# Four-layer graph attention: the fourth pT remainder after the next slot's first mask, three output sums on GpSimd, and one copy less for the last head

**Profile.** How to read it: one execution, slowest core, us unless ns; L and a number is a source line. 1 busy time by engine, 2 the same in 40 slices (tenths; PEclk the granted TensorE clock), 3 DMA queues, 4 the chain that set the end, 5 groups by cost and what they waited for, 6 DMA issues and landing times. The chain is left out here.

```text
span 514.7 us, 7883 instructions; the slowest of 8 cores (514.3 to 514.7 us)
## 1 busy us (share of the span) xinstructions
PE 477.1 (93%) x2808; PEld 387.5 (75%) x2808; DVE 342.5 (67%) x773; ACT 340.6 (66%) x710; POOL 272.7 (53%) x289
## 2 busy tenths in 40 slices
PE   7979889998889999989999999999999999889895
PEld 6657667877668778767988888888788877667684
DVE  4885698679988885875457455453354465988853
ACT  2797858696799985997364554544435445768972
POOL 2676497543965642567754534426344345556460
PEclk9999999999999999999999999999999999999999
DMA  7201101000000000070150000000000020000011
GB/s 201 46 21 43 41 22 22 0 2 1 1 1 0 2 1 0 2 204 2 41 144 0 1 0 2 0 1 0 1 1 1 0 83 1 9 2 2 3 41 42
DMA packets 12727, 12.70 MB, mean 25 GB/s; under 512 B 1680, under 2 KB 11024, under 8 KB 12688
## 3 DMA queue, kind: packets, MB, share of 16 engines
q1 hardware_dynamic: 12688, 12.20, 9.1%
HBM read 11.14 MB, written 1.05 MB: 24 GB/s over the span
## 5 line engine op out<-in xcount | busy, mean ns | idle before, releaser
L577 POOL TENSOR_SCALAR L_probs<-L_probs,L_row_recip 128x512 f32<-128x512 f32 x128 | 87.7, 700 | 92.0 <-DVE L_row_recip L901 91.5
L701 ACT ACTIVATE L_probs<-L_probs,L_row_shift 128x512 f32<-128x512 f32 x128 | 91.6, 717 | 39.4 <-DVE L_row_shift L892 39.4
L908 DVE TENSOR_TENSOR L_pT<-L_pT_ps,L_pT 128x512 fp32r<-128x512 f32 x120 | 79.2, 684 | 12.0 <-ACT L_pT L716 11.0
L1893 POOL TENSOR_TENSOR L_a<-L_a_full,L_a 128x512 fp32r<-128x512 f32 x32 | 41.6, 1302 | 85.5 <-ACT L_a_full L1928 85.5
L892 DVE CUSTOM_DVE_ANT_0 L_probs<-L_scores_ps,L_mask 128x512 f32<-128x512 f32 x128 | 80.8, 685 | 6.8 <-PE L_scores_ps L1163 6.8
L1195 PE MATMUL L_pT_ps<-ident,L_probs 128*128 128x128 f32 x480 | 68.2, 279 | 15.1 <-DVE L_pT L908 12.6
L1195 PEld LDWEIGHTS L_pT_ps<-ident,L_probs 128*128 128x128 f32 x480 | 52.2, 141 | 34.5 <-DVE L_pT L908 17.0
L1219 PE MATMUL L_oT_ps<-L_pT,L_v_sb 128*128 128x512 f32 x248 | 72.6, 414 | 2.5 <-ACT L_oT_part L685 2.5
L716 ACT ACTIVATE L_pT<-L_pT_ps 128x512 fp32r<-128x512 f32 x120 | 67.5, 596 | 2.3 <-PE L_pT_ps L1195 1.8
L1925 ACT ACTIVATE L_a<-L_a_full 128x512 fp32r<-128x512 f32 x32 | 20.2, 632 | 59.9 <-DVE L_a_full L2000 59.8
L1163 PE MATMUL L_scores_ps<-L_kT,L_qT 64*128 64x512 f32 x384 | 54.1, 410 | 4.3 <-DVE L_row_shift L892 1.4
(11 more groups left out here) (177 smaller groups left out, 861.0 us busy)
## 6 DMA issues: line engine op xcount, KB each, us to landing
L_first_stage<-L_qkv SPq DMA_DIRECT2D x6, 256.0 KB, 4.5
L_later_stage<-L_qkv SPq DMA_DIRECT2D x12, 128.0 KB, 3.2
L_w_stage<-L_W_cols SPq DMA_DIRECT2D x2, 512.0 KB, 7.5
L_attn_stage<-L_attn_t SPq DMA_DIRECT2D x4, 256.0 KB, 5.3
L_mix_stage<-L_A_w_t SPq DMA_DIRECT2D x4, 256.0 KB, 5.9
out<-res SPq DMA_DIRECT2D x4, 256.0 KB, 2.5
res<-x SPq DMA_DIRECT2D x4, 128.0 KB, 3.1
adj_sb<-adj SPq DMA_DIRECT2D x2, 256.0 KB, 7.2
```

The source lines that it names most:

```text
L577: nc.gpsimd.tensor_scalar(part, part, row_recip[:, h % 4, q:q + 1], 1.0, ALU.mult, ALU.mult,).then_inc(probs_ready, 1)
L701: nc.scalar.activation(part, part, ACT.Exp, bias=row_shift[:, h % 4, q:q + 1], scale=-1.0, accum_out=row_sum[:, h % 4, q:q + 1],).then_inc ...
L908: nc.vector.tensor_tensor(pT[LO][:, i % RING], pT_bank(h, t), exact(pT[HI][:, i % RING]), ALU.subtract).then_inc(pT_lo, 1)
L1893: nc.gpsimd.tensor_tensor(a_sb[LO][:, t], a_full[:, t], exact(a_sb[HI][:, t]), ALU.subtract).then_inc(tanh_lo, 1)
```

**Old kernel.**

- time, median of 3 runs: 516.58 us
- the profiled execution: its own time, and its span: 516.45 us, 514.7 us
- TensorE matmul busy: 477.1 us (93%)
- VectorE busy: 342.5 us (67%)
- ScalarE busy: 340.6 us (66%)
- GpSimd busy: 272.7 us (53%)
- ScalarE's exponentials idle behind VectorE's masks: 39.4 us, 30 times
- TensorE's transposes idle behind VectorE's remainders: 12.6 us, 23 times
- one mask; one remainder; one rounded half of a tile (means): 685 ns; 684 ns; 596 ns

**Reference program.**

```python
def attention(h, adj, Wq, Wk, Wv, Wo, bo):     # layers 0 and 3; layer 1 adds its own norm and the diagonal to the mask
    q, k, v = split_heads(h @ Wq), split_heads(h @ Wk), split_heads(h @ Wv)
    sim = jnp.einsum('bhid,bhjd->bhij', q, k) * DIM_HEAD ** (-0.5)
    sim = jnp.where(adj[:, None], sim, -jnp.finfo(sim.dtype).max)
    attn = jax.nn.softmax(sim, axis=-1)
    out = jnp.einsum('bhij,bhjd->bhid', attn, v)
    return merge_heads(out) @ Wo + bo

for layer in (L0, L1, L2, L3):
    h = jnp.maximum(_layernorm(x, axis=-1), 0.0)
    x = x + layer(h, adj)
```

**Modification.** Three edits. (1) In slots of the set `CARRIED` VectorE does not take the fourth remainder (t = 3) at the end of the slot but in the next one, behind the first of its four masks. By the program's indices these are slots 3, 6, 9, 10, 12, 14 to 18 and 20 to 22 of layers 0 and 1, and slots 2, 3 and 4 of layer 3: sixteen. (2) The output sums of pairs 1, 3 and 7 of layers 0 and 1 go from VectorE to GpSimd; VectorE keeps their remainders. (3) For the very last head ScalarE no longer copies the rounded half; VectorE reads it from PSUM in the sum, and the sum of the pair's other head is done ahead, on 64 partitions.

```diff
--- before.py
+++ after.py
@@ -163,6 +163,7 @@
     FILL_AT = {SLOT[START[BATCHES - 1]] + 1} if later else set()
     COPY_EARLY = {s for s in H_AT if sources and H_AT[s] == BATCHES}
     H_SLOT = {n: s for s, n in H_AT.items()}
+    CARRIED = {s for s in range(1, LAST - 1) if head_at(s) is not None and head_at(s + 3) is not None}
     KQ_FIRST = {n: s + (1 if sources else 0) for n, s in H_SLOT.items()}
     KQ_AT = [[max(SLOT[j] - 4 + i, KQ_FIRST.get(BATCH_OF[j], 0) + pair_of(j)) for i in range(2)] for j in range(PAIRS_ALL)]
 
@@ -198,6 +199,7 @@
             at = []
         return at + ([("y", Y_AT[s], part) for part in range(2)] if s in Y_AT else [])
 
+    CARRIED = {s for s in CARRIED if not last_chunks(s) and s not in LATE_SCORES and s + 1 not in LATE_SCORES and True}
     PLACED = [(s, c) for s in range(LAST) for c in early_chunks(s) + late_chunks(s) + last_chunks(s)]
     CHUNKS = BEFORE + [c for _, c in PLACED]
     NUMBER = {c: n for n, c in enumerate(CHUNKS)}
@@ -438,6 +440,16 @@
         if j > 0:
 
             engine.wait_ge(oT_lo, j)
+        if at_the_end(2 * j + 1):
+
+            engine.wait_ge(oT_copied, 2 * j + 1)
+            ops.tensor_tensor(oT_sum[0:HEAD], oT_parts[HI][0:HEAD], oT_parts[LO][0:HEAD], ALU.add)
+            for step, at in enumerate(tokens_of(j)):
+
+                engine.wait_ge(oT_copied, 2 * j + 2 + step)
+                ops.tensor_tensor(oT_sum[HEAD:P, at], oT_bank(2 * j + 1)[0:HEAD, at], oT_parts[LO][HEAD:P, at],
+                                  ALU.add).then_inc(oT_summed, 1)
+            return
         for step, at in enumerate(tokens_of(j)):
 
             engine.wait_ge(oT_copied, 2 * j + 2 + step)
@@ -461,6 +473,10 @@
             step = ops.tensor_scalar(normed_x[:, q], res[:, n % BATCHES, q], mean_var[0][:, q, 0:1], 0.0,
                                      ALU.subtract, ALU.max)
         step.then_inc(centred, 1)
+
+    def sum_on_pool(done):
+
+        return bool(later) and done + 1 in START[1:-1]
 
     def pair_done(s, last):
 
@@ -585,6 +601,9 @@
             nc.gpsimd.tensor_tensor(lo, later_staged(n), exact(hi), ALU.subtract).then_inc(later_lo, 1)
 
         def slot(s, follow):
+            shared = pair_done(s, True)
+            if shared is not None and sum_on_pool(shared):
+                output_sum(pool, nc.gpsimd, shared)
             now, ahead, done = head_at(s), head_at(s + 2), pair_done(s, follow is not None and s == LAST - 1)
             if done is not None:
                 output_sum(pool, nc.gpsimd, done)
@@ -681,7 +700,8 @@
             act.wait_ge(oT_done, h + 1)
             own = slice(h % 2 * HEAD, (h % 2 + 1) * HEAD)
             for at in tokens_of(h // 2 if h % 2 else None):
-                nc.scalar.activation(oT_parts[HI][own, at], oT_bank(h)[0:HEAD, at], ACT.Copy)
+                if not at_the_end(h):
+                    nc.scalar.activation(oT_parts[HI][own, at], oT_bank(h)[0:HEAD, at], ACT.Copy)
                 nc.scalar.activation(oT_parts[LO][own, at], oT_bank(h)[HEAD:P, at], ACT.Copy).then_inc(oT_copied, 1)
 
         def output_hi(j):
@@ -914,12 +934,14 @@
             if follow is not None and s == LAST - 1:
                 follow.dve(dve, SUMMED)
                 done = None
-            if done is not None:
+            if done is not None and not sum_on_pool(done):
                 output_sum(dve, nc.vector, done)
             late = s in LATE_SCORES
 
             def next_masks():
                 for n in range(4):
+                    if n == 1 and s - 1 in CARRIED:
+                        pT_rest(head_at(s - 1), RT - 1)
                     if n == 2 and s in H_AT and before:
                         norm_last(H_AT[s])
                     mask_scores(ahead // 2, ahead % 2, n)
@@ -954,7 +976,8 @@
             if norm is not None and own_norm(norm):
                 norm_again(norm)
             pT_rest(head, 2)
-            pT_rest(head, 3)
+            if s not in CARRIED:
+                pT_rest(head, 3)
             if ahead is not None and late:
                 next_masks()
                 for a in range(2):
```

**Estimate beforehand.** The prediction took TensorE as close to full in the attention stages, with every second slot full. Its terms, +1.7 - 0.8 - 1.8 - 0.4 = -1.3 us, gave 515.3 us, in a range of 511.5 to 518.0 us.

**After the run.** New time over old: 0.9974, so close to no change.

The changed kernel takes 515.09 us in the median of its runs, the kernel before, beside it on the same chips, 516.50 us: a ratio of 0.9974, with a 95% interval of 0.9967 to 0.9981, so 1.4 us less. In a few executions of either kernel the cores of one die show a lower granted clock and the time is 550 to 561 us; the ratios leave these out.

What follows compares the result with a forecast made beforehand.

Steps and rivals of the forecast that it cites:

- TensorE sets the time of the full slots: Attention slots without TensorE room: the new wait is lost there; three to five carried remainders cost +1.3 to +2 us.
- a new wait before the second transpose: In the slot after a carried remainder, TensorE's second transpose needs the later fourth remainder and waits 0.3 to 0.5 us.
- Carrying pays a little elsewhere: In slots with TensorE room, wait and earlier mask roughly cancel: 0 to -0.2 us each over eleven, about -0.8 us.
- The three sums: Three slots where VectorE holds back all masks for a 0.69 us output sum: -0.6 us each, -1.8 us.
- the longer sum on GpSimd at no cost: GpSimd takes 1.29 us for the output sum, but only ScalarE's rounding, behind an exponential, waits for it.
- The tail: Last head: each 0.38 us copy of the rounded half disappears; the first is on the last-ending chain, -0.4 us.

**Why the prediction was right, and where a term was mis-sized.**

**The outcome and its main cause.** The prediction was 515.3 us, in a range of 511.5 to 518.0 us; the kernel takes 515.09 us, 1.4 us less than before (ratio 0.9974, 0.9967 to 0.9981). The main cause of the gain is that VectorE no longer holds all masks of three slots behind an output sum. With the three sums on GpSimd as the only edit the kernel took 515.04 us against 516.52 us, and the stretches of its trace (from one slot's first score matmul to the next one's, median of the eight cores) are 1.57 us shorter in all. The shorter tail adds 0.66 us in the traces. The carried remainders (the fourth remainder of a slot taken in the next one), the edit that touches most slots, take 0.63 us back: without them the changed kernel's stretches are shortened by 2.15 us instead of 1.52 us, and it took 514.55 us.

**TensorE sets the time of the full slots: right.** The prediction read from the busy times that every second slot of layer 1 is full, with 7.56 us of TensorE work in 7.56 us. It said that an earlier mask is worth nothing there, and that the later fourth remainder brings a new wait before the second transpose. The traces show just that. In slot 16 the mask came 0.5 us sooner after the scores' start, and TensorE's second transpose began 0.38 us later. The three full slots behind a carried remainder grew by 0.61, 0.44 and 0.33 us, 1.38 us together; 1.3 to 2 us had been forecast. With only those three remainders put back in place, the growth in all three was gone and the kernel took 513.74 us, 2.8 to 3.0 us less than before. The wait itself was 0.61, 0.38 and 0.28 us in them, nearly the whole of their growth; 0.3 to 0.5 us had been forecast. The same wait of 0.28 us stands in slots that have room, and slot 15 became shorter all the same.

**Carrying pays a little elsewhere: right in the sum, not slot by slot.** Forecast were about -0.8 us over the other carried remainders, as the earlier mask and the wait nearly cancel. The difference between the changed kernel and the one with none carried, less the full slots, is 0.63 - 1.38 = -0.75 us. But it isn't spread evenly: slot 15 gains 0.30 us, slot 11 gains 0.31 us, the stretch behind slot 23 0.45 us and layer 3 0.15 us, while slot 5 loses 0.38 us and slot 17 0.16 us. And slot 11 only catches up what slot 10 lost: with the three remainders put back, its gain went too. Taken by the runs, then, the three remainders ahead of full slots cost 1.10 us net, and the other thirteen gain 0.47 us; the forecast was too high for both. The loss in slot 5 has a path that the prediction did not have. The remainder carried out of slot 3 holds back the masks of slot 4, these the normalisations on GpSimd, and these the sum in GpSimd's queue. The sum begins 2.44 us after the scores instead of 2.06 us, and TensorE waits 1.22 us instead of 0.85 us for the rounding behind it.

**The three sums: right in kind, a little large.** Forecast were -0.6 us each, -1.8 us. Alone the three slots gained 0.95, 0.67 and 0.61 us. Then 0.34 us came back in slots 6 and 7 and 0.35 us in slot 9; over all stretches 1.57 us are left. The prediction put the longer sum on GpSimd at no cost, as only ScalarE's rounding waits for it. In slot 5 that step failed: the rounding stood idle for 0.84 us behind the sum and TensorE's output projection for 0.85 us behind the rounding. The prediction gave the credit to GpSimd; the place in the queue is what matters. With the sum still on VectorE, one operation later, behind the first mask, the kernel took 514.14 us against 516.89 us beside it (ratio 0.9950, against 0.9968 with the sums on GpSimd), and its stretches are 2.35 us shorter in all. The Trainium skill, "Perfetto Trace Analysis", section "Tensor Engine Instruction (MATMUL, LD_WEIGHTS)", says that VectorE, ScalarE and GpSimd take their instructions strictly in order. The trace agrees: before the change, the masks of slot 19 stood behind a 0.69 us sum whose copy was late, and ScalarE was idle for 1.44 us; with the sum one place later it is idle for 0.36 us.

**The tail: the mis-sized term.** For the last head ScalarE no longer copies the rounded half, which is two copies of 0.38 us. Only the first was counted, -0.4 us. The second stood on ScalarE ahead of the rounding of the first half as well: in the trace before, ScalarE went from copy to copy and began to round at 506.99, 1.59 us after it had begun to copy. Now it begins after 0.92 us. The tail is 0.65 us shorter, and with this edit alone 0.66 us. The measured time of that kernel (516.23 against 516.52 us, interval 0.9976 to 1.0003) does not resolve it by itself; the stretches show it.

**The sum.** Forecast: +1.7 - 0.8 - 1.8 - 0.4 = -1.3 us. Found in the traces: +1.38 - 0.75 - 1.5 - 0.66 = -1.5 us (the -1.5 us is the kernel with none carried, -2.15 us, without its tail). Three of the four terms were off by about 0.3 us, and two of the errors went one way and one the other. So it is in part luck that the total came within 0.2 us. The parts taken alone do not add up to the whole, though: +1.95, -1.57 and -0.68 us make -0.3 us, not -1.5 us. The prediction didn't see this. The difference is 1.2 us. The largest piece is in slot 5, where the carried remainders beside a sum that is ahead of the masks cost 1.35 us. Of this 1.0 us came with a fall of the granted TensorE clock to 0.50, and 0.44 us was given back in slot 6. With the sum on GpSimd the clock did not fall, and 0.38 us of loss is left. Slots 5 to 7 make 0.5 us of the difference, slot 19 another 0.4 us and slot 11 0.3 us.

**What is open.** With sums on GpSimd the first mask of slot 8 begins 1.48 us after its scores, on all eight cores, and otherwise 1.12 us; this is what slot 9 gives back. What it waits for in these 0.36 us the trace doesn't name: in both traces its scores are ready 1.02 us after their start, and GpSimd's work on the adjacency mask ended 5.8 us before that start. No run isolated it. Why 0.34 us come back in slots 6 and 7 is open too.

**What to carry to other kernels.**

Before moving an operation off an in-order engine, look at what stands behind it in the queue: moving the 0.69 us sum one place back on the same engine gained more than the other engine did (2.35 us against 1.57 us by the stretches of the traces). And the other engine has a queue of its own, in which the moved work waits. When a piece of work is deferred, find its reader and ask, slot by slot, whether the reader's engine has room there; here the same edit paid in slots with room and cost 0.3 to 0.6 us in full ones, and choosing among them made 0.9974 into 0.9941. In a tail, count every operation ahead of the next step on its engine, not only the one that the chain of waits names first.

**What the runs showed of the hardware.**

With the carried remainders alone, a TensorE that had been idle for 1.92 to 1.95 us fell to half the granted clock on six of eight cores, while after 1.62 to 1.66 us of idle time at the same place in the kernel before none fell. The slot became 1.35 us longer in the median, and the next one 0.44 us shorter. The two cores that kept the full clock had been idle as long, for 1.93 and 1.95 us. The Trainium skill, "TensorE: Matmul & The Clock Gate", section "What's actually happening", describes a gate that lets the clock pass by how busy the engine has recently been. These traces agree, with a granted clock of 0.50 in the stretch from 61.7 to 65.1 us on core 1 and 1.00 there before. In the same slot a VectorE sum that takes 0.69 us elsewhere took 0.93 us when it ran beside a GpSimd operation for 0.38 us, and 1.16 us when it did for 0.61 us. And the slowest core need not be the typical one: in the profiled execution of the changed kernel, a stretch at 1.2 GHz between 13 and 16.6 us, ahead of anything that was changed, left core 0 2.4 us behind core 4 by slot 5, and its span is 2.4 us longer, more than the whole change is worth.
